# A four-layer graph network on one core: part of the edge sort given to GpSimd, record scatters interleaved with head additions, and work moved at the seams between stages

### What is the reference?

```python
edge_index = jnp.stack([src, dst])
x = _layernorm(x + gcn(x, edge_weight, edge_index))            # A_norm @ h, two matmuls, leaky relu, twice
x = _layernorm(x + gat(x, edge_index))                         # 8 heads, softmax over the edges of a target
x = _layernorm(x + interaction(x, edge_attr_4, edge_attr_32, edge_index))  # gathers, products, segment sum
x = _layernorm(x + graph_conv(x, edge_index))                  # mean over the edges of a source

def _layernorm(x, axis=-1, eps=1e-05):
    m = jnp.mean(x, axis=axis, keepdims=True)
    v = jnp.var(x, axis=axis, keepdims=True)
    return (x - m) / jnp.sqrt(v + eps)
```

### What was edited?

- Sort: of the 34 groups of four columns, groups 2 to 14 (52 columns) leave the one-hot products. GpSimd writes their pairs of code and weight, 8 bytes an edge, by 52 indirect DMAs into a table in HBM that a DMA has cleared at the start. When all have landed, the table is read back, and VectorE adds it to TensorE's sums where it copied these before.
- Attention: GpSimd's 40 record scatters are no longer all ahead of the head additions, but seven ahead of each.
- Semaphores: the five clearing blocks are gone. Those of the stages up to the attention are cleared by the sync engine within the node stage, the later ones not at all.
- Edge counts: the first four columns are summed at the end of the convolution, the others at the end of the attention, and no longer in the node stage.
- Layer norms (the first three): moments are settled block by block while the next block is measured, and ScalarE scales three of the eight blocks.

```diff
-def clear_semaphores(c):
-    with c.nc.Block() as block:
-        @block.sync
-        def _(sp):
-            for one in c.used:
-                sp.sem_clear(one)
-    c.semaphores.close()
-    c.used = []
+def finish_stages(c):
+    c.finished, c.finished_stack = c.used, c.semaphores
+    c.used, c.semaphores = [], ExitStack()
+
+def clear_finished(c, sp):
+    for one in c.finished:
+        sp.sem_clear(one)
...
+def count_edges(c, blocks, to, ready):
+    for b in blocks:
+        for k in range(NB):
+            last = c.nc.tensor.matmul(to[:, b:b + 1], counts(c, k, b), c.ones[:, 0:1], start=(k == 0),
+                                      stop=(k == NB - 1))
+    last.then_inc(ready, 1)
...
# order_edges
+        EARLY, SCATTER = 2, 13
+        by_tensor = [*range(EARLY), *range(EARLY + SCATTER, GROUPS)]
+        s0, s1 = EARLY * DG, (EARLY + SCATTER) * DG
+        spare = c.recs[:, TE:T, :].rearrange("p t r -> p (t r)")
+        back = spare[:, 0:2 * T2].rearrange("p (t a) -> p t a", a=2)
+        pairs = spare[:, 2 * T2:2 * T2 + 2 * (s1 - s0)].rearrange("p (t a) -> p t a", a=2)
+        index = c.place_i[:, 0:s1 - s0]
...
# sync
+                sp.wait_ge(zero_made, 1)
+                sp.dma_start(sorted_rows.rearrange("(p h t) a -> p h (t a)", p=P, h=2),
+                             zeros[:, 0:T2].unsqueeze(1).to_broadcast([P, 2, T2])).then_inc(sorted_cleared, 16)
...
                 sp.wait_ge(attr32_in, 32)
                 sp.wait_ge(filled, 16)
+                sp.wait_ge(c.pairs_sorted, 16 * (s1 - s0))
+                sp.dma_start(back, sorted_rows.rearrange("(p t) a -> p t a", p=P)).then_inc(pairs_back, 16)
                 sp.wait_ge(cleared, 16)
...
# scalar
                 act.wait_ge(ratio_ready, 1)
-                for g in range(GROUPS):
+                nc.scalar.copy(pairs[:, :, 0], code[:, s0:s1]).then_inc(pairs_ready, 1)
+                nc.scalar.copy(pairs[:, :, 1], weight[:, s0:s1]).then_inc(pairs_ready, 1)
+                for i, g in enumerate(by_tensor):
...
# gpsimd
+                pool.wait_ge(pairs_ready, 2)
+                pool.wait_ge(sorted_cleared, 16)
+                pool.wait_ge(indices_ready, 1)
+                for n in range(s1 - s0):
+                    nc.gpsimd.indirect_dma_start(sorted_rows[:, :],
+                                                 bass.IndirectOffsetOnAxis(ap=index[:, n:n + 1], axis=0),
+                                                 pairs[:, n, :], None).then_inc(c.pairs_sorted, 16)
...
# vector
                 digits(0)
-                for g in range(2):
-                    hot(g)
+                nc.vector.scalar_tensor_tensor(index, low[:, s0:s1], float(T2), high[:, s0:s1], ALU.mult, ALU.add) \
+                    .then_inc(indices_ready, 1)
+                for i in range(EARLY):
+                    hot(i)
                 digits(1)
...
-                chain(nc.vector.tensor_copy(c.code_i[:], perm_ps[:, 0:T2]))
-                chain(nc.vector.tensor_copy(c.w_sorted[:], perm_ps[:, T2:2 * T2]))
+                dve.wait_ge(pairs_back, 16)
+                chain(nc.vector.tensor_tensor(c.code_i[:], perm_ps[:, 0:T2], back[:, :, 0], ALU.add))
+                chain(nc.vector.tensor_tensor(c.w_sorted[:], perm_ps[:, T2:2 * T2], back[:, :, 1], ALU.add))
...
# layer_norm
-    def measure(b, y):
+    def measure(dve, b, y):
         nc.vector.bn_stats(stats[:, b, :], y).then_inc(measured, 1)
+        if b:
+            settle(dve, b - 1)
...
+    def root(act, y, out):
+        act.wait_ge(variance_ready, 1)
         nc.scalar.activation(spread[:], spread[:], ACT.Sqrt).then_inc(root_ready, 1)
+        act.wait_ge(centre_ready, 1)
+        for b in range(NB - BY_SCALAR, NB):
+            nc.scalar.activation(out(b), y(b), ACT.Identity, bias=centre[:, b:b + 1], scale=spread[:, b:b + 1]) \
+                .then_inc(scaled, 1)
...
-        for b in range(NB):
-            last = nc.vector.tensor_scalar(out(b), y(b), moments[:, b, 0:1], spread[:, b:b + 1],
-                                           ALU.subtract, ALU.mult)
-        chain(last)
+        nc.vector.reciprocal(spread[:], spread[:]).then_inc(shrink_ready, 1)
+        dve.wait_ge(shrink_ready, 1)
+        nc.vector.scalar_tensor_tensor(centre[:], moments[:, :, 0], -1.0, spread[:], ALU.mult, ALU.mult) \
+            .then_inc(centre_ready, 1)
+        for b in range(NB - BY_SCALAR):
+            nc.vector.tensor_scalar(out(b), y(b), moments[:, b, 0:1], spread[:, b:b + 1], ALU.subtract, ALU.mult) \
+                .then_inc(scaled, 1)
+        dve.wait_ge(scaled, NB)
...
# gcn: end of TensorE's program, end of ScalarE's
+                count_edges(c, range(FB), ps[0], numbers_ready)
...
+                root(act, lambda b: c.x[:, b, :], lambda b: c.x[:, b, :])
+                act.wait_ge(numbers_ready, 1)
+                nc.scalar.copy(c.numbers[:, 0:FB], ps[0][:, 0:FB])
...
# gat: GpSimd, then the end of TensorE's program
-                scatter_records(c, SCATTERED, TE)
                 for u in range(UNITS - 1):
+                    scatter_records(c, min(TE, SCATTERED + 7 * u), min(TE, SCATTERED + 7 * u + 7))
                     pool.wait_ge(heads_out, u + 1)
                     nc.gpsimd.tensor_tensor(own(u), own(u), head[:, u % 2, :], ALU.add).then_inc(heads_added, 1)
...
+                count_edges(c, range(FB, NB), turn_ps[0][:, 0, :], numbers_ready)
...
# interaction_nodes: sync, tensor, scalar
+            clear_finished(c, sp)
...
-            for b in range(NB):
-                for k in range(NB):
-                    last = nc.tensor.matmul(ps[5][:, b:b + 1], counts(c, k, b), c.ones[:, 0:1], start=(k == 0),
-                                            stop=(k == NB - 1))
-            last.then_inc(numbers_ready, 1)
             pe.wait_ge(turned_out, NB)
             pe.wait_ge(loaded, all_loaded)
-            pe.wait_ge(numbers_out, 1)
...
-            act.wait_ge(numbers_ready, 1)
-            nc.scalar.copy(c.numbers[:], ps[5][:, 0:NB]).then_inc(numbers_out, 1)
```

More of the change, by code:

```diff
@@ L149, in order_edges @@
                                   "tiles_past", "keys_of_tiles", "low_digits_hot"))
+    indices_ready, pairs_ready, sorted_cleared, pairs_back = (semaphore(c, n) for n in (
+        "indices_ready", "pairs_ready", "sorted_rows_cleared", "pairs_back"))
     HR = 3
+    sorted_rows = nc.dram_tensor("sorted_rows", [P * T2, 2], F32, kind="Internal").ap()
     with ExitStack() as stack:
@@ L208, in _ @@
                     .then_inc(filled, 16)
-                sp.wait_ge(zero_made, 1)
                 sp.wait_ge(placed, 2)
@@ L232, in _ @@
                 act.wait_ge(ratio_ready, 1)
-                for g in range(GROUPS):
+                nc.scalar.copy(pairs[:, :, 0], code[:, s0:s1]).then_inc(pairs_ready, 1)
+                nc.scalar.copy(pairs[:, :, 1], weight[:, s0:s1]).then_inc(pairs_ready, 1)
+                for i, g in enumerate(by_tensor):
                     for k in range(DG):
                         t = g * DG + k
-                        act.wait_ge(hot_ready, t + 1)
-                        nc.scalar.activation(hot_high[:, g % HR, k, 1, :], hot_high[:, g % HR, k, 0, :], ACT.Copy,
+                        act.wait_ge(hot_ready, i * DG + k + 1)
+                        nc.scalar.activation(hot_high[:, i % HR, k, 1, :], hot_high[:, i % HR, k, 0, :], ACT.Copy,
                                              scale=ratio[:, t:t + 1]).then_inc(hot_w_ready, 1)
@@ L304, in digits, with hot @@
                     chain(nc.vector.tensor_copy(low[:, at], part[:, at]))
[L306 to L309, removed]
+                def hot(i):
+                    t = by_tensor[i] * DG
+                    if i >= HR:
+                        dve.wait_ge(hot_used, i - HR + 1)
                     nc.vector.tensor_tensor(
-                        hot_low[:, g % HR, :, :], c.iota_row[:].unsqueeze(1).to_broadcast([P, DG, P]),
+                        hot_low[:, i % HR, :, :], c.iota_row[:].unsqueeze(1).to_broadcast([P, DG, P]),
                         low[:, t:t + DG].unsqueeze(2).to_broadcast([P, DG, P]), ALU.is_equal).then_inc(low_ready, 1)
                     for k in range(DG):
-                        nc.vector.tensor_scalar(hot_high[:, g % HR, k, 0, :], c.iota_tile[:],
+                        nc.vector.tensor_scalar(hot_high[:, i % HR, k, 0, :], c.iota_tile[:],
                                                 high[:, t + k:t + k + 1], code[:, t + k:t + k + 1],
@@ L318, in _ @@
                 digits(0)
-                for g in range(2):
-                    hot(g)
+                nc.vector.scalar_tensor_tensor(index, low[:, s0:s1], float(T2), high[:, s0:s1], ALU.mult, ALU.add) \
+                    .then_inc(indices_ready, 1)
+                for i in range(EARLY):
+                    hot(i)
                 digits(1)
-                for g in range(2, 6):
-                    hot(g)
+                for i in range(EARLY, 6):
+                    hot(i)
```

(92 more changed lines are left out.)

### What does the profiler show before the change?

One profiled execution on the slowest core, in us unless ns is written; L12 is line 12 of the kernel. 1 busy time (PEld: TensorE's weight loads), 2 busy tenths in 40 slices (PEclk: granted clock), 3 DMA queues, 4 the chain that ended last, 5 costly groups with the idle time before them and its releaser, 6 DMA issues. The chain is left out here.

```text
span 1516.8 us, 22426 instructions
## 1 busy us (share of the span) xinstructions
PE 1362.5 (90%) x6784; PEld 801.7 (53%) x6794; DVE 1107.9 (73%) x2005; ACT 743.2 (49%) x2013; POOL 732.7 (48%) x767
## 2 busy tenths in 40 slices
PE   5689899899998985999796699999999999985998
PEld 3245477644443475999775344444444444433443
DVE  8976588861407585899436699999999999986033
ACT  2145355400000354788512488788878878851100
POOL 0000299627770067010005788888888888830000
PEclk9889999999999897999768799999999999997999
DMA  8993000010000300260102544444444444401001
GB/s 234 60 164 105 1 2 1 14 39 16 16 16 2 112 10 13 84 108 1 36 3 97 187 145 143 155 143 147 152 140 153 151 138 156 143 9 62 1 14 42
DMA packets 98069, 122.05 MB, mean 80 GB/s; under 512 B 50193, under 2 KB 78289, under 8 KB 97953
## 3 DMA queue, kind: packets, MB, share of 16 engines
q1 hardware_dynamic: 81601, 49.06, 16.6%
q0 software_dynamic: 16352, 71.55, 14.8%
HBM read 100.22 MB, written 11.58 MB: 74 GB/s over the span
## 5 line engine op out<-in xcount | busy, mean ns | idle before, releaser
L637 POOL DMA_INDIRECT records<-recs,place_i x136 | 149.4, 1099 | 122.6 <-POOLq L878 44.0
L431 POOL TENSOR_SCALAR hot_i<-iota_row,il 128x128 f32<-128x128 bf16 x125 | 108.1, 881 | 179.1 <-DVE il L453 172.3
L1452 POOL DMA_INDIRECT far<-far_rows,far_node x150 | 167.3, 1115 | 44.3 <-issue 26.2
L1600 ACT ACTIVATE far<-far,recs 128x128 f32<-128x128 f32 x450 | 138.6, 386 | 0.0
L1058 PE MATMUL sum_ps<-wx,early_weights 128*128 128x65 f32 x1024 | 124.2, 276 | 0.0
L1058 PEld LDWEIGHTS sum_ps<-wx,early_weights 128*128 128x128 f32 x1024 | 121.9, 196 | 0.3
L367 PE MATMUL perm_ps<-hot_high,hot_low 128*128 128x400 f32 x272 | 97.3, 522 | 21.3 <-ACT hot_high L237 21.3
L752 PE MATMUL gcn_ps<-pair,hs 128*128 128x512 f32 x256 | 112.0, 600 | 3.2 <-DVE hs L820 3.2
L1497 PE MATMUL near_ps<-near_parts,hot_t 128*128 x450 | 89.0, 336 | 11.0 <-DVE hot_t L1629 11.0
L1589 ACT ACTIVATE pair<-f_ps,recs 128x256 f32<-128x256 f32 x150 | 72.1, 481 | 51.7 <-PE s_ps L1533 51.7
L530 PE MATMUL built_ps<-hot_i,hot_j 128*128 128x256 f32 x400 | 94.4, 379 | 0.0
(11 more groups left out here) (340 smaller groups left out, 3161.4 us busy)
## 6 DMA issues: line engine op xcount, KB each, us to landing
pair<-zeros SPq DMA_DIRECT2D x1, 8576.0 KB, 50.0
places<-local_rows SPq DMA_DIRECT2D x75, 64.0 KB, 3.8
s_high<-s_rows SPq DMA_DIRECT2D x8, 512.0 KB, 5.2
s_low<-s_rows SPq DMA_DIRECT2D x8, 512.0 KB, 7.3
records<-empty_record SPq DMA_DIRECT2D x1, 2925.0 KB, 61.0
far<-far_rows,far_node POOLq DMA_INDIRECT x150, 4.6
recs<-in_edge_attr SPq DMA_DIRECT2D x1, 2176.0 KB, 26.1
records<-recs,place_i POOLq DMA_INDIRECT x136, 2.2
```

The costliest lines, as they stand in the source:

```text
L431: nc.gpsimd.tensor_scalar(hot_i[:, g % 2, k, 1, :], c.iota_row[:], il[:, t + k:t + k + 1], None, ALU.is_equal).then_inc(hot_i_ready, 1)
L637: c.nc.gpsimd.indirect_dma_start(c.rows[:, :], bass.IndirectOffsetOnAxis(ap=c.place_i[:, t:t + 1], axis=0), c.recs[:, t, :], None).then_in ...
L1452: nc.gpsimd.indirect_dma_start(far[:, u % UNROLL, k, :], None, c.far[:, :], bass.IndirectOffsetOnAxis(ap=far_node[:, t:t + 1], axis=0)) \
L1600: last = nc.scalar.activation(far[:, r, k, m * MUL:(m + 1) * MUL], far[:, r, k, (4 + m) * MUL:(5 + m) * MUL], ACT.Copy, scale=c.recs[:, u ...
```

### What were the times without the change?

| what | before |
|---|---|
| time, median of 3 runs | 1518.13 us (1516.86 to 1519.11) |
| profiled execution | 1518.56 us, span 1516.8 us |
| busy: TensorE, VectorE, ScalarE, GpSimd | 1362.5, 1107.9, 743.2, 732.7 us |
| DMA engines' busy share, first five slices of 37.9 us, in tenths | 8, 9, 9, 3, 0 |
| VectorE held at the five seams with a clearing block (waits for L64) | 2.3, 1.4, 1.9, 2.6, 4.5 us |
| VectorE held at a seam without one (wait for L878) | 0.3 us |

### Faster or slower?

Change in run time: -4.8%.

The changed kernel took 1444.6 us (median of 4 runs, 1443.81 to 1447.09) against 1518.62 us beside it: a ratio of 0.9517, 95% interval 0.9501 to 0.9534, 74 us less. The profiled execution took 1444.14 us, its span is 1442.3 us. TensorE's busy time fell by 37.2 us (1362.5 to 1325.3 us), 35.2 us of it the sort's products (97.3 to 62.1 us); VectorE's fell too (1107.9 to 1082.6 us), and GpSimd's rose (732.7 to 798.4 us). Of the 74 us, TensorE gave up about half as work; the other half is waiting that went away.

The account below looks back on a forecast made before the run. The prediction took TensorE to set the sort's pace, with waits bounding the later stages. Gains of 32 (sort) + 18 (attention) + 8 (edge counts) + 11 (clearing) + 2 (layer norm) = 71 us gave 1518 - 71 = 1447 us, range 1430 to 1468.

Parts of the forecast that it names:

- The sort gives 32 us: Sort, paced by TensorE: 13 of 34 groups go to GpSimd; sides end near 138 and 137 us; 32 us gained.
- the 3 us held back for full DMA queues: Sort: 13 x 2.68 = 35 us leave the loop, but 32 us counted, the DMA engines being 9 tenths busy.
- Interleaving the record scatters gives 18 us: Attention: seven scatters and one addition take about 10 us, less than a unit's four tiles; TensorE's 18.5 us wait goes.
- The edge counts give 18 us in the node stage and take 10 back at the two seams: 8 us: Node stage gains 18 us; 12 us moves behind each of two stages, layer norm ends covering about 7; 8 us remain.
- The clearing blocks cost 11 us at five seams: Stage seams: cleared semaphores hold VectorE 12.7 us at five seams, against 0.3 at one without clearing; 11 us gained.
- The layer norms give 2 us: Layer norms: the third one was counted to give 2 us.
- The strongest other way, scatters 2.5 times as long against full queues: Sort: scatters take 3.4 us each, the sort ends near 242 us, time about 1548 us; chance of slower 0.04.

### Why was the prediction right?

The prediction was 1447 us, 1430 to 1468; measured 1444.6 us, and 1449.8 us on a second occasion.

The main cause is the shared sort, the second the interleaving in the attention. The sort, of which 52 of 136 columns went from TensorE's one-hot products to GpSimd's scatters, ended 32.0 us earlier (codes at 140.7 instead of 172.7 us); with that part alone undone the kernel took 1477.7 us, 30.6 us more than the changed kernel (1447.1 us, median of its nine runs on two occasions). The 40 record scatters that had stood ahead of the head additions no longer stop ScalarE and, through it, TensorE: the attention became 19.6 us shorter, and with that part alone undone the time was 1472.2 us, 25.1 us more.

- *The sort gives 32 us, because TensorE's shorter loop and GpSimd's scatters end nearly level.* Right in the balance: TensorE was forecast to end near 138 us and did at 138.6 us; GpSimd's side was forecast near 137 us, reading back included, and took until 140.7 us. That the 3 us held back for full DMA queues had the right size is luck. In the first profile the queues cost nothing at the end: the last scatter had landed 1.2 us after its end on GpSimd, as fast as in a run where the fill of the record table, a large DMA beside the sort, was moved behind it. What took the time were two scatters of 5.19 and 4.43 us beside two long operations of VectorE, 7.7 us more than two plain ones, which no term of the forecast has; without them, by an estimate from these rows, the 52 scatters would have taken 68.6 instead of 76.3 us, against 71 us forecast. On the second occasion the queues did cost: the last scatter landed 6.0 us after its end, and the codes came at 145.1 us; with the fill moved behind the sort they came at 141.0 us there.
- *Interleaving the record scatters gives 18 us, the length of TensorE's one wait.* Right, and a little low: 19.6 us by the traces. With the scatters alone put back ahead of the additions, that wait of TensorE was there again with 19.7 us, the attention took 202.0 us instead of 175.9 to 181.3 us, and the kernel 25.1 us more. The forecast priced the wait and left out the clock behind it: after the wait TensorE worked at a granted clock of 0.50, 50 products in 10 us where it does 94 at 1.00.
- *The edge counts give 18 us in the node stage and take 10 back at the two seams: 8 us.* Right in the net, by two errors that cancel. The node stage gave 15.1 us by the traces before and after, 12 to 14 us by putting the counts back; VectorE waits 11.2 us for its weights there as before, and what took the rest of the 18 us is not shown. The moved halves outlast the layer norms, hold ScalarE for 2.4 and 4.4 us, and take back 6.6 us at the seams by VectorE's waits (2.8 and 4.8 us, 0.5 us each with the counts put back), not 10. With the counts alone put back the kernel took 1453.1 us, 6.0 us more.
- *The clearing blocks cost 11 us at five seams.* Right: put back alone, they raise VectorE's waits at the seams by 11.2 us, and the time by 12.3 us, to 1459.4 us. Two seams kept waits of 2.8 and 4.8 us without the blocks, but these are the price of the moved counts: with the counts put back both were 0.5 us.
- *The layer norms give 2 us.* Seen only at the third: scaling five blocks took VectorE 2.37 us instead of 3.74 us for eight. At the first two the counts end later than the norm. No run undoes it alone.
- *The strongest other way, scatters 2.5 times as long against full queues,* did not come. A plain scatter took GpSimd 0.97 us beside full queues and idle ones alike. What the queues delay is the landing: with the fill out of the way the last scatter was issued at 136.1 instead of 135.4 us, but the median time to landing was 4.2 us instead of 11.9 us on the same chip. The Trainium skill, "DMA: Bandwidth & Descriptors", section "Queues, rings and completion order", says that a DMA engine takes turns, packet by packet, among the queues that it has work for. The landing times do not test this: any sharing of busy DMA engines would delay the scatters.

Put back one at a time, the four parts cost 30.6 + 25.1 + 6.0 + 12.3 = 74.0 us together; the whole change gave 74.0 us on the first occasion and 68.4 us (1518.2 - 1449.8) on the second. That the sums meet so closely is chance: against the changed kernel of the first occasion alone the four would cost 84.0 us, against that of the second 63.2 us. Within some 10 us the parts add up, and the traces show each mainly in its own stretch; that they are independent is not shown more closely.

The nine runs of the changed kernel differ by 10 us (1443.8 to 1453.9 us), and only part of this is explained. Of two profiled ones, with spans of 1442.3 and 1451.4 us, 4.4 us of the 9.1 us of difference lie in the sort and 2.5 us in the attention. The latter is TensorE's clock: in the first 10 us of the attention it was busy for 4.7 us in both, and in the next 10 us, busy throughout, it did 72 products at a granted clock of 0.75 in the first and 49 at 0.50 in the second, while its busy time over the stage grew by the same 2.5 us. (With the counts put back it did 94 at 1.00, and that attention was the shorter for it, 176.1 us.) The rest is spread over the stages, and why the clock rises later in one execution than in another stays open.

### What carries over to other kernels?

Where one engine's serial loop sets a stage, give an idle engine the part for which both end level, priced by a row of the same operation (here 52 scatters of 1.36 us, begun near 60 us, against a loop that ends 13 x 2.68 us earlier), and leave a few microseconds for landing and reading back. Where a slow engine has two jobs, look at which one another engine waits for and cut the other into pieces that fit its turns: the scatters were not shortened, only moved, and 20 us went away. Price such a wait of TensorE above its length where its clock is low when it resumes. Work moved into the shadow of another stage's end is paid for as far as it outlasts that shadow: look at what is left of the wait at the seam before counting it as free.

### What did the runs show of the hardware?

Two of the sort's scatters took 5.19 and 4.43 us where the plain ones take 0.97 us. GpSimd's timeline in the changed kernel, and VectorE's at the same time:

```profile
63.57 5.19 POOL L275 DMA_INDIRECT sorted_rows<-recs,place_i  x1 [0.31 <-issue]
69.06 4.43 POOL L275 DMA_INDIRECT sorted_rows<-recs,place_i  x1 [0.30 <-issue]
73.79 0.97 POOL L275 DMA_INDIRECT sorted_rows<-recs,place_i  x1 [0.30 <-issue]
```

```profile
63.25 4.67 DVE L327 TENSOR_TENSOR pair<-pair,shift 128x4352 f32<-128x4352 f32 x1
67.95 4.69 DVE L329 TENSOR_TENSOR pair<-pair,in_key 128x4352 f32<-128x4352 f32 x1
72.68 7.92 DVE L330 TENSOR_REDUCE place<-pair 128x68 f32<-128x4352 f32 x1
```

Each of the two runs until just after one of VectorE's two long operations with two inputs in SBUF (67.9 and 72.6 us), and the next starts behind it. The reduction that follows, with one input, is longer still (7.92 us), and the scatters beside it took 0.96 to 0.97 us: it is not any long operation of VectorE that goes with a long scatter. Full DMA queues are not the reason: with the fill of the record table moved away, the DMA engines stood still in that stretch, and the same two scatters still took 5.19 and 4.43 us. The busy times of 63 to 73 us there (us; busy us and instructions of TensorE, its weight loads, VectorE, ScalarE, GpSimd; granted clock, DMA share, GB/s):

```profile
63.00:73.00 10.00, 6.34 (x15) 3.08 (x13) 9.93 (x5) 1.11 (x4) 9.39 (x3) 0.84 0.01 0
```

and the two scatters on GpSimd's timeline:

```profile
63.72 5.19 POOL L275 DMA_INDIRECT sorted_rows<-recs,place_i  x1 [0.31 <-issue]
69.21 4.43 POOL L275 DMA_INDIRECT sorted_rows<-recs,place_i  x1 [0.30 <-issue]
```

The reading that VectorE's operations with two inputs hold GpSimd is an inference from these times; a kernel without those operations there was not run. The Trainium skill, "GPSIMD Engine Reference", section "Specifications", says that GpSimd's interfaces to SBUF are shared with VectorE and contended by VectorE instructions with two inputs in SBUF; the timelines agree with that. Together the two scatters cost 5.19 + 4.43 - 2 x 0.97 = 7.7 us of GpSimd's chain. By an estimate, about 2 us of this reached the codes in the first profile (140.7 us), since TensorE's side ended at 138.6 us all the same.

How long a scatter takes to land depends on what else the DMA engines carry. With the fill of the record table moved away, the median from issue to landing was 2.1 us for the 9 scatters issued at 60 to 80 us, 7.1 us for the 28 issued beside the clearing of the matrices (81 to 117 us), and 2.1 us again for the 16 behind it. In the changed kernel on the same chip, where the fill was under way until 115 us and the clearing until 144 us, it was 14.8, 12.9 and 6.9 us in the same stretches.
